# Attention and mixture-of-experts kernel: scatters straight after the positions, fewer register loads on TensorE, results gathered into 20 buffers

**Trace summary.** One profiled execution on the slowest core, in us unless ns is written; L12 is line 12 of the kernel. 1 busy time (PEld: TensorE's weight loads), 2 busy tenths in 40 slices (PEclk: granted clock), 3 DMA queues, 4 the chain that ended last, 5 costly groups with the idle time before them and its releaser, 6 DMA issues.

```text
span 562.8 us, 8677 instructions
## 1 busy us (share of the span) xinstructions
PE 465.2 (83%) x2272; PEld 336.3 (60%) x2272; DVE 296.5 (53%) x937; ACT 262.4 (47%) x519; POOL 302.7 (54%) x371
## 2 busy tenths in 40 slices
PE   3789999999999989999268787887788789994990
PEld 2555666666566444468257666676676667883770
DVE  2799899999988468312313223323323331274543
ACT  4778888888887441512103434434444442210200
POOL 2357666766665541878788554655433000445662
PEclk9899999999999998999868999999999999998896
DMA  4419434533532220448755757665644431356553
GB/s 140 167 65 375 161 112 155 182 114 112 180 120 76 93 94 1 149 188 272 288 168 200 250 206 247 215 232 199 210 173 150 140 104 76 112 138 204 176 157 130
DMA packets 40012, 91.90 MB, mean 163 GB/s; under 512 B 5024, under 2 KB 5024, under 8 KB 39712
## 3 DMA queue, kind: packets, MB, share of 16 engines
q1 hardware_dynamic: 32544, 62.00, 31.4%
q0 software_dynamic: 7424, 29.37, 15.9%
HBM read 49.92 MB, written 41.42 MB: 162 GB/s over the span
## 4 chain that ended last, share of the span: by engine, by line
PE 33%; POOL 19%; DVE 18%; issue 14%; ACT 9%; DMA 5%; SPq 1%; POOLq 1%; DVEq 0%; ACTq 0%
PE bank L467 20%; POOL x_slots L1248 5%; DVE xgT_lo L1095 5%; ACT xgT_hi L835 4%; POOL x2T L1285 4%; PE bank L652 4%; PE bank L568 4%; DVE top_v L942 3%; POOL arena L1183 3%; POOL arena L1186 3%; PE bank L479 3%; DMA resid<-x 2%; DVE arena L947 2%; DVE stats L905 2%; DVE resid L930 2%
## 5 line engine op out<-in xcount | busy, mean ns | idle before, releaser
L467 PE MATMUL bank<-ring,xgT_hi 128*128 x376 | 75.3, 298 | 31.4 <-DVE xgT_lo L1095 30.6
L467 PEld LDWEIGHTS bank<-ring,xgT_hi 128*128 128x128 f32 x376 | 59.4, 192 | 50.2 <-issue 50.0
L1115 DVE TENSOR_TENSOR act_both<-bank,silu_sb 128x128 f32<-128x128 f32 x47 | 13.7, 292 | 98.9 <-ACT silu_sb L840 98.9
L1223 POOL TENSOR_TENSOR ring<-x2T,ring 128x1536 fp32r<-128x1536 f32 x16 | 55.5, 3470 | 1.4
L840 ACT ACTIVATE silu_sb<-bank 128x128 f32<-128x128 f32 x47 | 13.1, 278 | 90.5 <-PE bank L467 90.5
L467 PE MATMUL bank<-ring,xgT_lo 128*128 x188 | 53.6, 285 | 0.0
L1095 DVE TENSOR_TENSOR xgT_lo<-bank,xgT_hi 128x512 fp32r<-128x512 f32 x47 | 32.5, 692 | 38.4 <-ACT xgT_hi L835 38.4
L1254 POOL CAST ring<-x2T 128x1536 fp32r<-128x1536 f32 x16 | 23.5, 1466 | 52.6 <-PE bank L467 50.5
L1285 POOL DMA_INDIRECT x2T<-y_rows,gidx x32 | 34.9, 1091 | 29.7 <-POOL gidx L1280 23.0
L467 PE MATMUL bank<-tokens_hi,shgu_hi 128*128 128x512 f32 x96 | 38.7, 404 | 9.6 <-DVE sh_act L901 9.6
L652 PE MATMUL bank<-const_sb,x2T 128*128 128x128 f32 x188 | 29.4, 281 | 16.2 <-DMA x2T<-x_slots 16.2
(11 more groups left out here) (155 smaller groups left out, 1256.0 us busy)
## 6 DMA issues: line engine op xcount, KB each, us to landing
x2T<-w_experts POOLq DMA_DIRECT2D x16, 768.0 KB, 4.8
x_slots<-x2T SPq DMA_DIRECT2D x47, 256.0 KB, 2.6
x2T<-x_slots SPq DMA_DIRECT2D x47, 256.0 KB, 2.8
y_rows<-xg_sb SPq DMA_DIRECT2D x47, 256.0 KB, 2.1
resid<-x SPq DMA_DIRECT2D x16, 256.0 KB, 3.3
arena<-ctx SPq DMA_DIRECT2D x16, 256.0 KB, 3.5
x_rows<-arena SPq DMA_DIRECT2D x16, 256.0 KB, 2.0
result<-resid SPq DMA_DIRECT2D x16, 256.0 KB, 2.1
```

The source lines that it names most:

```text
L467: last = mm(ps, a[i], b[k], start=start and n == 0, stop=stop and n == len(terms) - 1)
L1223: nc.gpsimd.tensor_tensor(dst, src, hi.bitcast(F32), ALU.subtract).then_inc(done, 1)
```

**Old kernel.**

| | us |
|---|---|
| median of three runs | 563.14 |
| the profiled execution | 564.59 |
| its span, first to last instruction | 562.8 |
| TensorE busy in it | 465.2 |
| VectorE, ScalarE, GpSimd busy | 296.5, 262.4, 302.7 |
| mean granted TensorE clock, of full | 0.961 |

**Computes.**

```python
x2 = layernorm(x)
shared_out = silu(x2 @ shared_gate.T) * (x2 @ shared_up.T) @ shared_w_down.T
topk_vals, topk_idx = top_k(softmax(x2 @ gate_w.T), 2)       # then normalised to sum 1
out_e = (silu(x2 @ gate_e.T) * (x2 @ up_e.T)) @ w_down[e].T  # inner size 128
y = x + shared_out + sum over the two experts of topk_val * out_e
```

**Modification.**

1. **Rounding off GpSimd.** ScalarE's `weights_hi(2, 8)` and `split_tokens_hi(1)` and `down_weights_hi` run ahead of `shared_silu(0, 2)`. `shd_lo` moves from GpSimd to VectorE (after `shared_multiply(0, 3)`). GpSimd's next instruction behind `tokens_lo` is the first scatter.
2. **First two experts.** Their raw load is issued two tiles of tokens earlier; ScalarE and VectorE split them (behind the last scatter), not GpSimd.
3. **Group 2's `tokens_hi`/`tokens_lo`** move into the expert loop, iterations 4 to 7.
4. **One load a tile on TensorE**, between `transposes` and `turn_act`, kept in a register until `down`. The wait on the expert's weights goes to VectorE's `slots_lo`, two tiles ahead. `tile_edge` gives each expert at least one tile.
5. **Gathers**: 20 buffers (8 as before, 12 over ring slots 0 and 1), indices straight from `pos_i`, a wait only on `y_added` ten tiles back. VectorE's additions start inside group 2.

```diff
-YTILES = 4
+YTILES = 10
 YBUFS = YTILES * CHOICES
+SPLIT_FIRST = 2
...
-            def gate_up(j):
-                at = weights_at(j)
-                need = pe.value_load(tile_need[0:1, j:j + 1], min_val=1, max_val=E)
+            def gate_up(j, at):
                 pe.wait_ge(xgT_lo_ready, j + 1)
-                pe.wait_ge(expert_split, need)
...
-            def down(j):
-                at = weights_at(j)
+            def down(j, at):
                 pe.wait_ge(actT_lo_ready, j + 1)
...
+            at = [weights_at(0)]
...
             for j in range(SLOT_TILES):
-                gate_up(j)
+                gate_up(j, at[j])
                 if j + 2 < SLOT_TILES:
                     transposes(j + 2)
+                if j + 1 < SLOT_TILES:
+                    at.append(weights_at(j + 1))
...
-            weights_hi(2, 4)
-            shared_silu(0, 2)
-            weights_hi(4, 6)
-            shared_silu(0, 3)
-            weights_hi(6, 8)
+            weights_hi(2, 8)
             split_tokens_hi(1)
             for m in range(SB):
                 down_weights_hi(m)
+            shared_silu(0, 2)
+            shared_silu(0, 3)
...
+            for t in range(PAIRS):
+                act.wait_ge(rows_scattered[t], 16 * CHOICES)
+            act.wait_ge(sh_out_psum, GT)
+            act.wait_ge(down_lo_ready, SB)
+            for e in range(SPLIT_FIRST):
+                first_experts_hi(e)
...
+            def slots_lo(j):
+                dve.wait_ge(expert_split, dve.value_load(tile_need[0:1, j:j + 1], min_val=1, max_val=E))
+                apart(dve, dve_passed)
+                rest(xgT_halves[j % 2][1], ps_xgT[j % 2][:, :], xgT_halves[j % 2][0], xgT_lo_ready, xgT_hi_ready, j + 1)
...
+                if 4 <= j < 4 + GT:
+                    split_tokens_lo(2, [j - 4])
...
+                add_results(*((0, 0), (0, 2), (2, 5), (5, 7))[m])
             split_tokens_lo(3)
+            add_results(7, 11)
+            shared_add(2, 0)
+            shared_add(2, 1)
+            add_results(11, 14)
+            shared_add(2, 2)
+            shared_add(2, 3)
+            add_results(14, 18)
             for m in range(SB):
                 shared_multiply(3, m)
                 split_act_lo(3, m)
-                add_results(2, m)
+                add_results(18 + 4 * m, min(22 + 4 * m, CHOICES * PAIRS))
...
-            for m in range(SB):
-                rest(*(w[:, m * D:(m + 1) * D] for w in (shd_lo, shd_sb, shd_hi)),
-                     weights_lo_ready, weights_hi_ready, len(WEIGHT_BLOCKS) + m + 1)
...
+            for turn in range(CHOICES * PAIRS):
+                t, k, buf = turn // CHOICES, turn % CHOICES, turn % YBUFS
+                wait(pool, y_added, t - YTILES + 1)
+                nc.gpsimd.indirect_dma_start(y_in[buf], None, y_rows[:, :],
+                                             bass.IndirectOffsetOnAxis(ap=pos_i[:, k * PAIRS + t:k * PAIRS + t + 1], axis=0)).then_inc(y_gathered[t % YTILES], 16)
```

More of the change, by code:

```diff
@@ L255, in slot @@
             return ring[:, e % RING * SLOT:(e % RING + 1) * SLOT]
[L257 to L258 removed]
+        y_in = [x2T[:, i * D:(i + 1) * D] for i in range(2 * GT)]
+        y_in += [ring_f32[:, i * D:(i + 1) * D] for i in range(YBUFS - 2 * GT)]
+        assert (YBUFS - 2 * GT) * D <= 2 * SLOT
         shgu_halves, shd_halves, act_halves = (shgu_hi, shgu_lo), (shd_hi, shd_lo), (act_hi, act_lo)
@@ L348, in build @@
         y_stored = [sem("y_stored0"), sem("y_stored1")]
-        y_gathered = [sem(f"y_gathered{i}") for i in range(YBUFS)]
-        yidx_ready, y_half_added, y_added = sem("yidx_ready"), sem("y_half_added"), sem("y_added")
+        y_gathered = [sem(f"y_gathered{i}") for i in range(YTILES)]
+        y_half_added, y_added = sem("y_half_added"), sem("y_added")
         out_stored = sem("out_stored")
@@ L700, in _ @@
                 if j >= 2:
-                    down(j - 2)
+                    down(j - 2, at[j - 2])
             pe.wait_ge(tokens_lo_ready, 2 * GT)
@@ L819, in down_weights_hi, with split_tokens_hi @@
             def down_weights_hi(m):
[L820 to L824, removed]
+                copy(shd_hi[:, m * D:(m + 1) * D], shd_sb[:, m * D:(m + 1) * D]).then_inc(down_hi_ready, 1)
+            def split_tokens_hi(g, tiles=range(GT)):
+                for t in tiles:
+                    wait(act, sh_up_psum, g * SB if g > 1 else 0)
                     copy(tokens_halves[0][:, t * D:(t + 1) * D], tile_of(x2T, g * GT + t)).then_inc(tokens_hi_ready, 1)
@@ L1095, in rest, with split_tokens_lo @@
                 tt(dst, src, hi.bitcast(F32), ALU.subtract).then_inc(done, 1)
-            def split_tokens_lo(g):
-                for t in range(GT):
+            def split_tokens_lo(g, tiles=range(GT)):
+                for t in tiles:
                     cols = slice(t * D, (t + 1) * D)
@@ L1118, in expert_act_lo, with down_weights_lo, first_experts_lo @@
                 rest(actT_halves[j % 2][1], ps_actT[:, 0:P], actT_halves[j % 2][0], actT_lo_ready, actT_hi_ready, j + 1)
+            def down_weights_lo(m):
+                cols = slice(m * D, (m + 1) * D)
+                rest(shd_lo[:, cols], shd_sb[:, cols], shd_hi[:, cols], down_lo_ready, down_hi_ready, m + 1)
+            def first_experts_lo(e):
+                hi, lo = (slot(e)[:, half * EXPERT:(half + 1) * EXPERT] for half in range(2))
+                rest(lo, raw[e], hi, expert_split, first_hi, e + 1)
+            for m in range(SB):
+                down_weights_lo(m)
+            wts = r_w[:, :].rearrange("p (k t) -> p k t", k=CHOICES)
+            dve.wait_ge(route_exp, 1)
+            then(ts(r_sum[:, :], r_exp[:, :], 1.0, None, ALU.add))
+            then(nc.vector.reciprocal(wts[:, 0], r_sum[:, :]))
+            then(tt(wts[:, 1], r_exp[:, :], wts[:, 0], ALU.mult))
+            for t in range(GT):
+                shared_add(0, t)
             for t in range(ROWS_LOW):
@@ L1124, in _ @@
                 split_act_lo(1, m)
-            split_tokens_lo(2)
+            for e in range(SPLIT_FIRST):
+                first_experts_lo(e)
             shared_add(1, 0)
@@ L1150, in _ @@
                 split_act_lo(3, m)
-                add_results(2, m)
-            for t in range(GT):
-                add_results(3, t)
+                add_results(18 + 4 * m, min(22 + 4 * m, CHOICES * PAIRS))
             dve.wait_ge(y_added, PAIRS)
@@ L1258, in split_expert @@
                     load_raw(e + 2)
-            for t in range(PAIRS):
-                pool.wait_ge(rows_scattered[t], 16 * CHOICES)
-            pool.wait_ge(sh_out_psum, GT)
-            for e in range(E):
-                if e == 2:
-                    pool.wait_ge(sh_out_psum, 2 * GT)
+            for e in range(SPLIT_FIRST):
+                pool.wait_ge(expert_split, e + 1)
+                load_raw(e + 2)
+            pool.wait_ge(sh_out_psum, 2 * GT)
+            for e in range(SPLIT_FIRST, E):
                 if e >= RING:
```

73 lines of the change are left out of this document (26 added, 47 removed).

**After the run.** The kernel now needs 13.1% less time.

The changed kernel takes **489.16 us** (median of 4 runs, 487.63 to 490.35), against 562.41 us (561.19 to 564.29) before: a ratio of 0.869, 95% interval 0.866 to 0.873. The forecast was 492. The profiled execution took 490.35 us, with a span of 488.5.

A forecast was written before the change was run, and what follows sets the result against it. TensorE's idle time bounds the kernel: before the loop, once a tile in it, and in the tail. 562.8 less 10.0, 40.1 and 21.0 is 491.7, forecast 492 us; range 477 to 509.

The forecast's parts named there:

- The collision: Before the loop: GpSimd's roundings stretch VectorE's routing chain, positions 5.7 us later, bounds 0 and 8.
- 6.6 to 7 us later: Before the loop: delay of all TensorE's stage 2, since shared_multiply(0, 1) comes late in the routing chain.
- 1.2 for the clock: Before the loop: us lost to TensorE's clock through two holes of 3 to 4 us.
- Rival (a): Before the loop: no collision, positions at 222, gate_up(0) at 277, kernel 484 us; chance 0.12.
- the 2.80 taken: Loop: us a tile without the two loads ahead of gate_up, 44 tiles making 123.2 us.
- the 2.73 that I had for the lower bound: Loop: us a tile at tile 4 of the kernel before, where gate_up followed without a hole.
- where I had 6: Loop: us added to the tiles' time, 4 for tokens_lo meeting GpSimd's instructions and 2 for late tiles.
- The 2 us for late tiles: Loop: allowance for tiles DMA brings late at some 260 GB/s, from a range of 0 to 10 us.
- rival (d): Loop: the hole is a wait on xgT_lo hiding the loads; 3.75 us a tile, kernel 528 us; chance 0.06.
- rival (e): Loop: VectorE's waits for new experts expose the split at 15 changes, 88.5 us, kernel 580; chance 0.02.
- Rival (c): Loop: it meets DMA or another engine at 3.2 us a tile, kernel 508 us; chance 0.07.
- Rival (b): Tail: DMA, not GpSimd, limits gathers, pace stays 2.0 us, kernel 505.5 us; chance 0.11.

The follow-up runs named there:

- dve_rounds: Changed kernel with eight of GpSimd's twelve roundings moved to VectorE (in its wait for counts, behind the positions and tile tables); 486.69 us.
- loads_back: Changed kernel with all three register loads a tile put back on TensorE, the wait for the weights left on VectorE; 529.01 us, ratio 0.938.
- load_ahead: Changed kernel, still one register load a tile, but directly ahead of gate_up instead of behind the next tile's transposes; 488.24 us.
- copied_index: Changed kernel with each gather's position first copied by GpSimd and waited for; 20 buffers and the additions' order kept; 496.90 us, ratio 0.883.
- tail_before: Changed kernel with the whole former tail: 8 buffers, copied positions with a register's loop and `apart`, additions in former places; 511.55 us, ratio 0.908.

**Why the prediction was right, point by point.**

**The start: mechanism right, gain 12.7 instead of 10.0.** The collision was two-sided as worked out: 4.96 us later for `pos_i` (5.7 taken), `shared_multiply(0, 1)` at 222.48 (223 taken), the early down product over at 275.9 and no wait behind it. `dve_rounds` shows the cause. Mis-sized was the step from there to the end of the early down product: "6.6 to 7 us later" and 1.2 for the clock, less 1.1, were to give 7.05. Measured from `MAX8`, `shared_multiply(0, 1)` comes 5.96 later, the shared down product starts 5.56 later (29.86 against 24.30) and the early product of group 1 ends 4.4 later. The 1.2 taken for the clock don't show: TensorE stood at half clock (granted 0.50) from 216 to 220, but was back at full (1.00) from 221 and still waited 1.26 us for `sh_act` at 223.23, so the slow stretch fell inside that wait. The kernel before had one too, 0.50 from 213 to 215. Rival (a), no collision, is excluded; of the 8 us that it would bring, `dve_rounds` with eight of the twelve roundings gone gives 5.7.

**The loop: gain 39.6 against 40.1, by two errors that cancel.** A tile without a hole takes 2.68 us, less than the 2.80 taken and than the 2.73 that I had for the lower bound: 44 x 0.12 = 5.3 us too much. Iterations without holes would make 3.9 + 44 x 2.68 = 121.8; the measured 133.7 leave 11.9 us of holes, where I had 6. That the sum came out within 0.5 us is luck. The 2 us for late tiles were too small: the array waits 3.1 us for them by the page, and the one of 1.50 with the clock behind it makes two tiles 3.9 us longer ((4.40 + 4.83) - 2 x 2.68). The list of waits names 5.2 of the 11.9 (3.1, 1.4 for `actT_lo`, 0.7 "issue"); the rest, slower tiles behind the waits among it, was not taken apart. That the two register loads made the hole, not `xgT_lo`, is what `loads_back` shows (rival (d) falls), with one addition by `load_ahead`: it was enough to leave one load a tile, and its place behind the transposes earned nothing. VectorE waited for an expert's weights (`ring`) five times, 0.72 us at most, and TensorE never for `xgT_lo`: rival (e) falls. Rival (c), 3.2 us a tile, falls by the mean of 133.7 / 46 = 2.9. The Trainium skill, "DMA: Bandwidth & Descriptors", section Latency and other measured facts, has about 600 ns as the floor of a register load; the trace disagrees, with 0.30 us for the median one here, though 0.55 in `load_ahead`.

**The tail: gain 22.2 against 21.0.** Gathers came 1.31 apart (1.27 taken), no hole, no half clock, the last addition 0.7 us behind the last matmul. From there to the end it is 2.6 us, 3.0 taken. Rival (b) is out: the pace was GpSimd's own. What the prediction didn't see is which piece of the change did it. It named the pace and the buffers together; the buffers alone are worth nothing once the pace is there, and about half of what a gather lost before came with `apart`, which it didn't name.

**What to carry to other kernels.**

The engine named as a wait's releaser may have been done for long: when the row of weight loads beside it says "issue", look for register loads in the sequencer, and count them in series, since here one was hidden behind queued matmuls and the second and third were not. Small instructions of VectorE in a serial chain pay most when GpSimd is given work beside them (6.4 us on 15.6 here), so give GpSimd its rounding outside such a chain, or let VectorE do it in the chain's own waits. Before adding buffers, undo each part of a repair alone, and each at its full size: in this tail order and buffers cost 2 and 0 us singly, and the pace 7.7 with only half of it undone, but all of it together 22.

**What the runs showed of the hardware that I had not expected.**

- GpSimd pays little in the collision: its roundings go from 1.24 to 1.31 us, while VectorE's products go from 0.43 to 1.4 and a copy of 15 numbers from 0.17 to 1.04.
- Between a copy on GpSimd and the gather that uses it lie 0.27 us in `copied_index`, and 0.79 to 0.83 in the first eight gathers of `tail_before`, where a 17 ns semaphore increment stands between them. Whether a register picks the column makes little of it (0.81 to 0.86).
- Moving VectorE's collisions out of the loop (3.64 us down to 0.69 for one instruction) gained nothing (489.41 against 489.16 us); the waits on loaded tiles were longer in that trace, 6.5 against 3.1 us.
